# Quantised feed-forward rebuilt: weights quantised a stage ahead, rows by chunks, tiles by pairs

**Profile.** One profiled execution on the slowest core, in us unless ns is written; L12 is line 12 of the kernel. 1 busy time (PEld: TensorE's weight loads), 2 busy tenths in 40 slices (PEclk: granted clock), 3 DMA queues, 4 the chain that ended last, 5 costly groups with the idle time before them and its releaser, 6 DMA issues. The chain is left out here.

```text
span 1375.0 us, 40097 instructions
## 1 busy us (share of the span) xinstructions
PE 1196.0 (87%) x14800; PEld 898.8 (65%) x14800; DVE 819.2 (60%) x3006; ACT 719.2 (52%) x1570; POOL 333.9 (24%) x708
## 2 busy tenths in 40 slices
PE   5899999866675899999977999999999999888555
PEld 2677777636663577777754888888888887323323
DVE  2677777757844356556554655555555554471587
ACT  2677777537832345445424655555555554555233
POOL 1112212155500011111100443443443443211000
PEclk9899999999966799999988999999999999999855
DMA  2442333100000533323202444454454443000001
GB/s 70 109 103 74 72 76 71 31 1 1 0 0 5 165 86 85 93 82 102 78 23 75 123 127 119 126 134 121 124 134 123 128 131 90 1 0 0 23 1 31
DMA packets 89477, 100.99 MB, mean 73 GB/s; under 512 B 13128, under 2 KB 78608, under 8 KB 89232
## 3 DMA queue, kind: packets, MB, share of 16 engines
q1 hardware_dynamic: 89360, 99.40, 27.3%
HBM read 87.62 MB, written 11.74 MB: 72 GB/s over the span
## 5 line engine op out<-in xcount | busy, mean ns | idle before, releaser
L1382 POOL TENSOR_TENSOR d_p<-d_p,d_rtotal 128x289 f32<-128x289 f32 x256 | 170.8, 667 | 246.1 <-DVE d_rtotal L1522 246.1
L1516 DVE CUSTOM_DVE_ANT_0 d_p<-bank,d_low 128x289 f32<-128x289 f32 x256 | 112.4, 439 | 180.4 <-PE bank L1411 180.4
L1481 ACT ACTIVATE d_p<-d_p,d_nmax 128x289 f32<-128x289 f32 x256 | 137.7, 538 | 98.9 <-DVE d_nmax L1516 98.8
L1424 PE MATMUL bank<-d_pT,d_xr 32*128 32x128 f32 x5120 | 160.9, 275 | 0.0
L1411 PE MATMUL bank<-x_keyT,d_q 128*128 128x289 f32 x512 | 154.8, 423 | 2.5 <-DVE d_nmax L1516 1.3
L1424 PEld LDWEIGHTS bank<-d_pT,d_xr 32*128 32x128 f32 x5120 | 148.7, 187 | 8.8 <-issue 1.5
L435 ACT ACTIVATE a_p<-a_p,a_nmax 128x257 f32<-128x257 f32 x256 | 109.4, 499 | 73.1 <-DVE a_nmax L468 73.1
L1146 PEld LDWEIGHTS bank<-c_w,c_hs 128*128 128x128 f32 x1024 | 120.9, 194 | 14.8 <-issue 14.8
L1530 DVE STREAM_TRANSPOSE d_pT<-d_p 128x320 f32<-128x320 f32 x256 | 128.6, 502 | 1.1 <-POOL d_p L1382 1.1
L1137 PE MATMUL bank<-yT,c_w 128*128 128x512 f32 x256 | 117.5, 603 | 4.6 <-DMA c_w<-in_L_ffn_w 4.6
L1146 PE MATMUL bank<-c_w,c_hs 128*128 128x128 f32 x1024 | 121.1, 277 | 0.0
(11 more groups left out here) (289 smaller groups left out, 2098.5 us busy)
## 6 DMA issues: line engine op xcount, KB each, us to landing
d_xr<-key_rows SPq DMA_DIRECT2D x256, 160.0 KB, 3.1
d_low<-mask_low SPq DMA_DIRECT2D x64, 144.5 KB, 3.4
a_ctT<-in_ctxT SPq DMA_DIRECT2D x64, 128.5 KB, 2.1
a_low<-mask_low SPq DMA_DIRECT2D x64, 128.5 KB, 3.1
c_ct<-in_ctx SPq DMA_DIRECT2D x64, 128.0 KB, 2.3
key_rows<-c_ct SPq DMA_DIRECT2D x128, 64.0 KB, 2.0
c_w<-in_L_ffn_w SPq DMA_DIRECT2D x8, 514.0 KB, 3.9
xT<-in_xT SPq DMA_DIRECT2D x4, 256.0 KB, 3.7
```

The source lines that it names most:

```text
L1382: nc.gpsimd.tensor_tensor(p, p, rtotal[:, b % 2, g:g + 1].broadcast_to([128, KEYS]), ALU.mult).then_inc(normed, 1)
L1424: ins = nc.tensor.matmul(O[j], xr[rows, b % 2, k, :], pT[rows, b % 2, :, 32 * k:32 * k + 32], start=(k == 0), stop=(k == BLOCKS - 1))
L1481: nc.scalar.activation(p, p, ACT.Exp, bias=nmax[:, b % 2, g:g + 1], scale=-1.0, accum_out=total[:, b % 2, g:g + 1]).then_inc(exp_made, 1)
L1516: nc.vector.tensor_tensor_reduce(P[:, b % 2, g, 0:KEYS], S[u % 2], low[:, b % 4, :], -1.0, 3.4e38, ALU.add, ALU.min, accum_out=nmax[:, b % ...
```

**Old kernel.**

| what | value |
|---|---|
| median of 3 runs (lowest to highest) | 1377.0 us (1371.32 to 1379.61) |
| the profiled execution: its time, its span | 1376.77 us, 1375.0 us |
| last VectorE instruction of the recurrent layer ends | 1287.89 us |
| first tile's product (L2101) starts | 1312.04 us |
| last tile's product starts; last addition ends | 1362.92 us; 1369.27 us |
| 1309 to 1364 us: busy of PE, DVE, ACT | 37.07, 49.12, 21.80 us of 55 |
| granted TensorE clock, 1278 to 1303, 1309 to 1364 us | 0.84, 0.53 |
| VectorE per tile: L2101, L2105, L2117, L2119, L2090 | 748, 686, 478, 427, 351 ns |
| VectorE per tile: L2107, L2109, L2111, L2115, L2094 | 154, 164, 154, 213, 144 ns |
| ScalarE: SiLU L2073; its table load | 687 ns; 1283 ns |
| weights on VectorE: L1983, three of L1999, L2000, L2001 | 1753, 1530, 960, 961 ns |
| GpSimd: a 128x512 scale and shift in the recurrent layer (L1795) | 0.77 us |

**Computes.**

```python
def _weight_quant(w):
    scale = 1.0 / jnp.clip(jnp.mean(jnp.abs(w)), 1e-05)
    return jnp.clip(jnp.round(w * scale), -1.0, 1.0) / scale      # value only
def _act_quant(x):
    scale = 127.0 / jnp.clip(jnp.max(jnp.abs(x), axis=-1, keepdims=True), 1e-05)
    return jnp.clip(jnp.round(x * scale), -128.0, 127.0) / scale  # value only
def _bitlinear(x, w):
    return jnp.einsum('bsi,oi->bso', _act_quant(x), _weight_quant(w))
gate = silu(_bitlinear(x, w_gate))          # 128 -> 512
up = _bitlinear(x, w_up)                    # 128 -> 512
return _bitlinear(gate * up, w_down)        # 512 -> 128; added to the residual
```

**Change tried.** The weights are loaded at the start of the recurrent layer and quantised on VectorE between its last steps. The rows are handled in four chunks: VectorE finds the maxima and scales, GpSimd rounds and clips, ScalarE makes the bf16 copy. The loop is written out; most of its order is by pairs of tiles. The small operations on the maxima are done once for a pair; ScalarE now does the scaling and rounding of the hidden rows (`quantise`), VectorE still clips. The hidden rows have a ring of eight buffers.

```diff
@@ recurrent_1 (SP, PE, DVE)
+            sp.dma_start(z.w[:].rearrange("p n d -> p (n d)"), t["L1_ffn_w"]).then_inc(z.loaded, 16)
...
             up(3)
+            pe.wait_ge(z.wsum, 1)
+            nc.tensor.matmul(SUM[3][:, 0:3], core.mean_w[:], z.wmean[:], start=True, stop=True).then_inc(z.wmean_made, 1)
             down(2)
             last_mean(1)
+            pe.wait_ge(z.wmean_kept, 1)
             down(3)
...
+            dve.wait_ge(z.loaded, 16)
+            v.tensor_reduce(z.wmean[:], z.w[:], AXX, ALU.add, apply_absolute_value=True).then_inc(z.wsum, 1)
             finish(0)
             centre(LAST, yT, xT, 0, SUM[0])
+            dve.wait_ge(z.wmean_made, 1)
+            then(v.tensor_scalar(z.wmean[:], SUM[3][:, 0:3], 1.0 / 512, TINY, ALU.mult, ALU.max))
+            v.reciprocal(z.winv[:], z.wmean[:]).then_inc(z.wmean_kept, 1)
+            dve.wait_ge(z.wmean_kept, 1)
+            for m in range(3):
+                then(v.tensor_scalar(z.w[:, m, :], z.w[:, m, :], z.winv[:, m:m + 1], ROUND, ALU.mult, ALU.add))
             finish(1)
             centre(LAST, yT, xT, 1, SUM[1])
+            then(v.tensor_scalar(z.w[:], z.w[:], -ROUND, 1.0, ALU.add, ALU.min))
+            v.tensor_scalar(z.wq[:], z.w[:], -1.0, None, ALU.max)
             finish(2)
@@ quantised_ffn_1, PE
+            for c in range(NCH):
+                turn_rows(core.yT, c, Y[c], y_turned)
+                turn_rows(core.xT, c, X[c], x_turned)
+            turn_quantised(0)
+            gate_up(0)
+            gate_up(1)
+            for c in range(1, NCH):
+                turn_quantised(c)
+            for pair in range(1, PAIRS + 3):
+                for n in (2 * pair, 2 * pair + 1):
+                    if pair < PAIRS:
+                        gate_up(n)
+                    if 0 <= n - 4 < TILES:
+                        turn(n - 4)              # waits for clip(n - 4)
+                    if 0 <= n - 5 < TILES:
+                        down(n - 5)              # waits for turned(n - 5)
@@ ACT
+            def quantise(n):
+                act.wait_ge(mult_made, n // 2 + 1)
+                nc.scalar.activation(h[:, n % RING, :], h[:, n % RING, :], ACT.Identity, bias=plus_round[:, 0:1], scale=mult[:, n:n + 1]).then_inc(rounded, 1)
...
+            for c in range(NCH):
+                keep_rows(c)
+            keep_quantised(0)
+            act.wait_ge(scales_made, 1)
+            silu(0)
+            silu(1)
+            for c in range(1, NCH):
+                keep_quantised(c)
+            act.wait_ge(consts, 2)
+            for pair in range(1, PAIRS + 2):
+                for n in (2 * pair, 2 * pair + 1):
+                    if pair < PAIRS:
+                        silu(n)
+                    if 0 <= n - 4 < TILES:
+                        turned(n - 4)            # waits for turn(n - 4)
+                    if 0 <= n - 2 < TILES:
+                        quantise(n - 2)
@@ POOL
+            def quantise_rows(c):
+                rows = q[:, c].rearrange("p m d -> p (m d)")
+                pool.wait_ge(q_scaled, c + 1)
+                nc.gpsimd.tensor_scalar(rows, rows, ROUND, -ROUND, ALU.add, ALU.add).then_inc(q_rounded, 1)
+                pool.wait_ge(q_rounded, c + 1)
+                nc.gpsimd.tensor_scalar(rows, rows, QMAX, QMIN, ALU.min, ALU.max).then_inc(q_made, 1)
@@ DVE
+            def scale_rows(c):
+                cols = slice(4 * c, 4 * c + 4)
+                rows = Y[c].rearrange("p (m d) -> p m d", m=4)
+                dve.wait_ge(y_turned, c + 1)
+                then(v.tensor_reduce(rows_in[:, cols], rows, AXX, ALU.max, apply_absolute_value=True))
+                then(v.tensor_scalar(rows_in[:, cols], rows_in[:, cols], TINY, None, ALU.max))
+                then(v.reciprocal(inv[:, cols], rows_in[:, cols]))
+                then(v.tensor_scalar(inv[:, cols], inv[:, cols], QMAX, None, ALU.mult))
+                v.tensor_tensor(q[:, c], rows, inv[:, cols].unsqueeze(2).broadcast_to([128, 4, 128]), ALU.mult).then_inc(q_scaled, 1)
...
+            for c in range(NCH):
+                scale_rows(c)
...
+            v.nop(nofuse=True).then_inc(scales_made, 1)
+            dve.wait_ge(x_kept, NCH)
+            for pair in range(PAIRS + 3):
+                for n in (2 * pair, 2 * pair + 1):
+                    if pair < PAIRS:
+                        hidden(n)                # waits for silu(n); product, row maximum
+                    if 0 <= n - 6 < TILES:
+                        finish(n - 6)            # waits for down(n - 6)
+                if pair < PAIRS:
+                    scale(pair)                  # four small operations for two tiles
+                for n in (2 * pair - 2, 2 * pair - 1):
+                    if 0 <= n < TILES:
+                        clip(n)                  # waits for quantise(n)
```

More of the change, by code:

```diff
@@ L1559, in _, with __init__, recurrent_1 @@
                 project(TURNS, -1)
-def recurrent_1(core, t):
+class Quantised:
+    def __init__(self, core, own):
+        self.w, self.wq = core.sb("f_w", [128, 3, 512], ctx=own), core.sb("f_wq", [128, 3, 512], BF16, own)
+        self.wmean, self.winv = core.sb("f_wmean", [128, 3], ctx=own), core.sb("f_winv", [128, 3], ctx=own)
+        self.loaded, self.wsum, self.wmean_made, self.wmean_kept = (core.sem(f"f_w{n}") for n in ("_loaded", "sum", "mean_made", "mean_kept"))
+def recurrent_1(core, t, z):
     nc = core.nc
     EXP, K, KCH = 192, 4, 4
+    ROUND, TINY = 1.5 * 2.0 ** 23, 1e-5
     ALONE, CONV, MLP, LAST = (n * NCH for n in range(4))
@@ L1597, in _ @@
                 sp.sem_clear(handle)
+            sp.dma_start(z.w[:].rearrange("p n d -> p (n d)"), t["L1_ffn_w"]).then_inc(z.loaded, 16)
+            sp.wait_ge(z.loaded, 16)
         @block.tensor
@@ L1916, in _, with quantised_ffn_1 @@
             scale(LAST, yT, 3)
-def quantised_ffn_1(core, t):
+def quantised_ffn_1(core, t, z):
     nc = core.nc
-    INNER, KCH = 512, 4
+    INNER, KCH, RING = 512, 4, 8
     ROUND = 1.5 * 2.0 ** 23
     QMAX, QMIN, TINY = 127.0, -128.0, 1e-5
+    PAIRS = TILES // 2
     with ExitStack() as own:
@@ L1929, in quantised_ffn_1 @@
         sem = core.sem
-        wq = sb("f_wq", [128, 3, INNER], BF16)
-        wmean, winv = sb("f_wmean", [128, 3]), sb("f_winv", [128, 3])
         xqT = sb("f_xqT", [128, TOK], BF16)
[L1933 to L1962, removed]
-                ins.then_inc(q_turned, 1)
[L1965 to L2007, removed]
@@ L2012, in quantised_ffn_1 @@
[L2012 to L2020, removed]
@@ L2021, in quantised_ffn_1 @@
[L2021 to L2049, removed]
-                            down(i, j - 2)
-                        if not (first and j == 0):
-                            turn(i, j - 1)
-                pe.sem_inc(d_made, 2)
-                peeled(pe, TURNS, body)
-                down(TURNS, -2)
-                turn(TURNS, -1)
-                down(TURNS, -1)
-            @block.scalar
-            def _(act):
-                def turned(i, j):
-                    n = i * 2 + j
-                    act.wait_ge(t_made, n + 1)
-                    act.wait_ge(d_made, n + 1)
-                    nc.scalar.activation(hT[:, j % 2].rearrange("p k q -> p (k q)"), T[j % 2], ACT.Identity,
-                                         bias=bias_round[:, 0:1]).then_inc(t_copied, 1)
-                def body(i, first, last):
-                    for j in range(2):
-                        act.wait_ge(alpha_made, i * 2 + (j + 1))
-                        act.wait_ge(g_made, i * 2 + (j + 1))
-                        nc.scalar.activation(gs[:, j, :], G[j], ACT.Silu, scale=alpha[:, j:j + 1]).then_inc(silu_made, 1)
-                        if not (first and j == 0):
-                            turned(i, j - 1)
-                act.sem_inc(t_copied, 2)
-                peeled(act, TURNS, body)
-                turned(TURNS, -1)
-            @block.vector
-            def _(dve):
-                v = nc.vector
-                def finish(i, j):
-                    n = i * 2 + j
-                    dve.wait_ge(d_made, n + 3)
-                    row = core.out[:, bass.ds(n, 1), :].rearrange("p a d -> p (a d)")
-                    v.scalar_tensor_tensor(row, DN[j % 2], sd[:, j % 2:j % 2 + 1], row, ALU.mult, ALU.add).then_inc(finished, 1)
-                def scale(i, j):
-                    v.tensor_copy(alpha[:, j % 2:j % 2 + 1], sg[:, bass.ds(i * 2 + j, 1)]).then_inc(alpha_made, 1)
-                def body(i, first, last):
-                    for j in range(2):
-                        n = i * 2 + j
-                        J = slice(j, j + 1)
-                        dve.wait_ge(silu_made, n + 1)
-                        v.scalar_tensor_tensor(h[:, j, :], U[j], su[:, bass.ds(n, 1)], gs[:, j, :], ALU.mult, ALU.mult).then_inc(gu_free, 1)
-                        if not (last and j == 1):
-                            scale(i, j + 1)
-                        dve.wait_ge(gu_free, n + 3)
```

(153 more changed lines are left out.)

**After the run.** The kernel now needs 1.5% less time.

The kernel after takes 1355.83 us (median of 4 runs, 1351.89 to 1357.39) against 1376.18 us before (4 runs): a ratio of 0.985, with a 95% interval of 0.9813 to 0.9887. The profiled execution took 1356.1 us.

A forecast was written before the change was run, and what follows sets the result against it. VectorE was taken to bound the feed-forward before, with a chain through the engines' orders pacing the new loop; preparation -11.3, loop -11.5 and drain +3.8 sum to -19 us, so 1358 us, range 1349 to 1366.

The forecast's parts named there:

- Preparation: Feed-forward, from the last normalisation to the first tile's product: first product near 1300.7, 11.3 us earlier.
- four chunks of VectorE work: Preparation of the rows: four chunks at 2.05 us each, two passes of 0.69 and three small operations.
- the SiLU's table load: Preparation: a load of 1.28 us, summed after the scales and before a SiLU of 0.69 us.
- The weight work in the recurrent layer: 5.6 us of VectorE work goes into the recurrent layer's waits, such as the 6.4 us one, and should cost nothing there.
- The loop: From first to last product: about 39.5 us against 50.9, 11.5 us saved; VectorE's own work about 2.45 us a tile.
- The chain: Loop: clip, turn, bf16 copy, rounding, second SiLU, product, maximum, addition, four small operations, next pair's clip: about 5.9 us a pair.
- The pair: Loop: one pair of tiles takes about 5.9 us through the chain, with a turn of 1.15 us.
- the first two pairs: Start of the loop: these pairs lack the chain, so the last product starts near 1340.
- The drain: From the last product to the last addition: 6.35 us becomes about 10.1, 3.75 us lost.
- The ScalarE rounding: Loop, on ScalarE: about 0.65 us, as for the bf16 copy and the pair's second SiLU.

**Why the prediction was right in its sum, and where its terms were off.**

**The outcome and its main cause.** The kernel went from 1376.18 to 1355.83 us; 1358 was forecast, with a range of 1349 to 1366. The main cause is that VectorE, whose work and waits set the time of both stages, has less to do between the last normalisation and the last product. The stretch from the last normalisation to the first tile's product went from 24.15 to 11.26 us, as the weights left it and the rows come by chunks. The stretch from the first to the last product went from 50.88 to 40.52, as VectorE's own steps for a pair of tiles fell from 6.95 us to 4.55; a chain of waits kept 0.9 to 1.3 us of that for most pairs. The end after the last product gave 2.9 us back.

**Preparation: forecast -11.3, measured -12.9.** The mechanism held: with rows by chunks and the weights out of the way, what is left ahead of the first SiLU is the first chunk's turn, four chunks of VectorE work (8.16 us measured, 8.2 forecast) and the scales. The term that failed is the SiLU's table load, which the sum put behind the scales with 1.28 us. The trace has it at 1295.71, released by the up product, and it had ended, at 1296.99, before VectorE came to the scales; the SiLU began at 1297.85, right after them. Neither half of this rebuilding gives the gain alone. With only the weights moved ahead, the first product of the kernel before came 2.8 us earlier: the rows' own path, two turns of all the rows with waits of 3.40 and 3.29 us and VectorE's passes between them, then set the time. With only the weights put back into the kernel after, the first product came at 19.79 us, 4.4 earlier than before but 8.5 later than in the kernel after, and the last addition 6.5 us later, because the rows by chunks are too short to hide them. What the chunks, GpSimd's rounding, ScalarE's copy and the merging of the two blocks give one by one was not tried.

**The weight work in the recurrent layer: forecast free.** It nearly was: from the last VectorE instruction ahead of this work to the end of the normalisation the layer grew from 41.61 to 41.86 us, 0.25 us for 5.5 us of work on VectorE (1.74 for the sum, 0.16 + 0.17 + 1.53 for the mean and scaling, 0.95 + 0.96 for the clips).

**The loop: forecast 39.5 us from first to last product, measured 40.5.** The chain was named rightly: a clip frees the turn, then on ScalarE the copy, the rounding and the pair's second SiLU follow in program order, then VectorE's product, and the next clip comes behind it. The proof is the kernel with only two orders changed, both gate and up products ahead of the turns and the second SiLU ahead of the copy: its later pairs took 4.55 us, VectorE's own steps without a wait, and first to last product fell from 40.5 to 34.1 us. Two terms were mis-sized, in opposite directions. The pair was forecast at 5.9 us, for turns at the low clock; that was met at 5.88 where the turn took 1.12 us, but four of the last six pairs took 5.4, with the first turn at 0.66 to 0.74 us, as the granted clock was 0.76 to 0.83 from 1310 us on, not the 0.53 of the loop before. The six took 33.2 us instead of 35.4. And the first two pairs were taken as free of waits, which left 4.1 us from the first to the fourth product; it took 7.3. VectorE waited 2.28 us ahead of the third tile: GpSimd's rounding was given no time of its own on the path, and took 1.93 us and 0.62 us for the two passes over a chunk. With the later chunks' turns and copies put behind the second pair, that wait vanished, first to fourth product took 4.95 us, and the last addition came 2.0 us earlier.

**What made the loop shorter.** Fewer VectorE steps for each tile did. In the kernel before VectorE had no wait from the first product to the last, so its own steps were the pace, 6.95 us for two tiles in the steady loop; without a wait it took 4.55 in the kernel with the two orders changed. Of these 2.4 us the two scaling and rounding steps are about 1.0 (0.51 from start to start in the kernel before). With them back on VectorE, the rest kept, first to last product took 43.9 us: 3.4 us more than in the kernel after, a part of it through a lower granted clock in that execution (0.50 to 0.72). So the rounding alone accounts for at most 3.4 of the 10.4 us gained, taken out last. The remaining 7 us come with the pairs' shared small operations, the missing copy of the scale, the ring of eight buffers and the written-out loop; these were not tried one by one.

**The drain: forecast 3.75 us lost, measured 2.9.** The same orders do it: the last rounding waits behind copies, and these behind turns. The forecast of 10.1 us reckoned with turns at the low clock; it took 9.2, with the last turn at 0.66 us. With only the later chunks' turns and copies moved the same drain, its four turns at 1.06 to 1.11 us, took 9.7, so about 0.5 of the 0.9 us is the clock's; the rest was not traced further.

**The ScalarE rounding** was priced at about 0.65 us. It took 0.80 us, and 0.70 from its start to that of the SiLU behind it. The Trainium skill, page "ScalarE: Activation LUTs", section "What ACT_TABLE_LOAD costs", gives 186 ns and 0.833 ns an element, and 93 ns for each per-partition operand: an estimate of 0.80 us for 512 elements with a scale and a bias. By that rule, the trace agrees (804 ns).

So the sum, -19 us against -20.4 in the traces, came this close in part by luck, through errors that cancelled: 1.6 us in the preparation (1.3 of them the table load), 2.2 us in the six later pairs and 0.9 us in the drain on one side, 3.2 us in the first two pairs on the other (2.3 of them the wait for GpSimd's rounding).

**What to carry to other kernels.**

In a loop written over in-order engines, follow one buffer's release through the program order of each engine until it comes back to its start: where that sum is longer than the busiest engine's own steps (here 5.4 against 4.55 us), it is the period, even with VectorE idle for about a fifth of the time and ScalarE for more than a quarter. A change of two orders was worth more here (6.5 us from first to last product) than the move of the rounding (3.4 us). Work put on an idle stage is worth what the remaining path leaves uncovered, so the parts of a rebuilding do not add: moving the weights ahead was worth 2.8 us alone and 6.5 us as the last part. Price the helper engine too, and look at what stands behind its result in the other engines' programs.

**What the runs showed of the hardware that was not expected.**

- On GpSimd, an addition followed by an addition over 128x512 numbers took 1.93 us in each of four passes, a minimum followed by a maximum over the same tile 0.62 us, and a scale and shift with per-partition operands 0.77 us in the same kernel. The Trainium skill, page "GPSIMD Engine Reference", section "Elementwise — side-by-side cycle accounting", gives 769 ns for 512 elements as the best case of a tight loop. The scale and shift agrees; the minimum and maximum, at 0.62 us, is below that best case, and there the measurement decides; the two additions are far above it. Why the passes differ stays open: no run varied the operation alone.
- VectorE and GpSimd took longer beside each other: with the weights put back, VectorE's passes over them took 4.53 us while GpSimd rounded, instead of 3.44 with GpSimd idle, and the GpSimd clip beside them 1.20 instead of 0.61 us. The Trainium skill, page "Perfetto Trace Analysis", section "Optimizing Scalar/DVE Operations", warns that the two share a read port, so that moving work from one to the other might not help; by that rule, the trace agrees.
- In one and the same steady loop the granted clock of TensorE changed from pair to pair: turns of 0.66 and 1.12 us, pairs of 5.41 and 5.88 us. With the two orders changed, the stretch of 1316 to 1326 us had the full clock (1.00), at about the same busy time of TensorE (5.9 of 10 us) as in the windows of the kernel after with 0.76 to 0.83 (5.8 to 6.3).
